# Attention for pairs of heads over 512 tokens, beside the projections of the same tile

**Trace summary.** How to read it: one execution, slowest core, us unless ns; L and a number is a source line. 1 busy time by engine, 2 the same in 40 slices (tenths; PEclk the granted TensorE clock), 3 DMA queues, 4 the chain that set the end, 5 groups by cost and what they waited for, 6 DMA issues and landing times.

```text
span 872.2 us, 15703 instructions; the slowest of 8 cores (828.4 to 872.2 us)
## 1 busy us (share of the span) xinstructions
PE 659.6 (76%) x4531; PEld 298.1 (34%) x4607; DVE 479.1 (55%) x655; ACT 301.2 (35%) x531; POOL 275.3 (32%) x317
## 2 busy tenths in 40 slices
PE   2858664589796979878698997779999995754462
PEld 1323221234343434333343443334344442321220
DVE  6439981245856375586545658653466553543432
ACT  3334330264342353344144433414543433211100
POOL 2111230113515134152322505323144253544310
PEclk9988987799998999999799999979999998766687
DMA  8998999867666676675766758567466676135321
GB/s 201 222 219 185 175 288 168 166 165 206 134 195 176 171 206 163 174 190 131 174 159 187 183 157 182 136 133 199 135 198 152 154 173 118 58 70 110 86 84 40
DMA packets 144554, 140.08 MB, mean 161 GB/s; under 512 B 90622, under 2 KB 107444, under 8 KB 144336
## 3 DMA queue, kind: packets, MB, share of 16 engines
q1 hardware_dynamic: 130512, 109.87, 49.0%
q0 software_dynamic: 13952, 29.12, 18.4%
HBM read 107.39 MB, written 23.25 MB: 150 GB/s over the span
## 4 chain that ended last, share of the span: by engine, by line
PE 43%; DMA 16%; DVE 15%; issue 12%; ACT 6%; SPq 5%; POOL 2%; DVEq 1%; ACTq 0%; POOLq 0%
PE pRG L381 14%; PE pRG L423 6%; PE pA L563 6%; PE pB L550 6%; DMA s_rb<-rscr 5%; PE pRG L550 3%; PE pRG L563 2%; SPq L1495 2%; DMA wscr<-s_w 2%; DMA s_w<-wcat 2%; DMA dscr<-s_d 2%; DVE s_lnx L894 1%; ACT L664 1%; DVE s_ktil L1038 1%; DVE s_x L958 1%
## 5 line engine op out<-in xcount | busy, mean ns | idle before, releaser
L381 PE MATMUL pRG<-s_lnxT,s_w 128*128 128x512 bf16 x1241 | 303.1, 394 | 56.8 <-DMA s_w<-wcat 21.1
L381 PEld LDWEIGHTS pRG<-s_lnxT,s_w 128*128 128x128 bf16 x1280 | 124.9, 100 | 218.0 <-issue 85.4
L423 PE MATMUL pRG<-s_pre,s_d 128*128 128x512 bf16 x459 | 118.4, 391 | 20.2 <-DVE s_pre L943 15.3
L1357 POOL DMA_DIRECT2D rscr<-s_ssb x40 | 22.8, 573 | 230.5 <-ACT s_ssb L793 230.5
L714 ACT ACTIVATE s_post<-pRG 128x512 bf16<-128x512 f32 x120 | 69.2, 594 | 69.9 <-PE pRG L423 69.5
L943 DVE CAST s_pre<-pRG 128x512 bf16<-128x512 f32 x70 | 47.6, 687 | 47.5 <-PE pRG L381 47.3
L423 PEld LDWEIGHTS pRG<-s_pre,s_d 128*128 128x128 bf16 x480 | 42.4, 99 | 69.1 <-issue 26.5
L699 ACT CAST s_pre<-pRG 128x512 bf16<-128x512 f32 x50 | 29.3, 586 | 97.3 <-PE pRG L381 97.1
L563 PE MATMUL pA<-s_wbig,s_ln2T 128*128 128x512 bf16 x236 | 55.8, 388 | 9.0 <-DMA s_ln2T<-s_ln 8.8
L1320 POOL TENSOR_SCALAR_AFFINE_SELECT s_dsb<-s_dsb 128x1024 bf16<-128x1024 bf16 x36 | 44.0, 1224 | 55.0 <-ACT s_dsb L778 54.8
L732 ACT ACTIVATE s_zT<-pRG 128x512 bf16<-128x512 f32 x40 | 23.8, 597 | 101.4 <-PE pRG L381 97.8
(11 more groups left out here) (150 smaller groups left out, 887.0 us busy)
## 6 DMA issues: line engine op xcount, KB each, us to landing
s_w<-wscr SPq DMA_DIRECT2D x128, 256.0 KB, 3.8
s_d<-dscr SPq DMA_DIRECT2D x96, 128.0 KB, 4.2
s_x<-x SPq DMA_DIRECT2D x22, 512.0 KB, 6.4
s_rb<-rscr POOLq DMA_DIRECT2D x40, 256.0 KB, 5.6
y<-s_x SPq DMA_DIRECT2D x20, 512.0 KB, 2.9
s_xa<-x SPq DMA_DIRECT2D x18, 512.0 KB, 6.2
s_w<-wcat POOLq DMA_DIRECT2D x32, 256.0 KB, 7.3
wscr<-s_w SPq DMA_DIRECT2D x32, 256.0 KB, 7.5
```

Of the source, the lines that this page charges most:

```text
L381: ins = pe.matmul(ps, wr[i % NW][:, dc * 128:(dc + 1) * 128], lnxT[u % 2][:, dc, :], start=(dc == 0), stop=(dc == 7))
L423: ins = pe.matmul(ps, dr[i % ND][:, tap * 128:(tap + 1) * 128], pre[:, j, tap:tap + 512], start=(tap == 0), stop=(tap == 3))
```

**Old kernel.**

| | before |
|---|---|
| time, median of 3 runs | 895.18 us |
| lowest and highest run | 871.95 and 910.89 us |
| the profiled execution's own time | 873.75 us |
| its span (slowest core, core 2) | 872.2 us |
| span of the even cores 0, 2, 4, 6 | 862.7, 872.2, 865.5, 866.7 us |
| span of the odd cores 1, 3, 5, 7 | 848.8, 841.7, 828.4, 840.9 us |
| PE (TensorE) busy | 659.6 us (76%), 4531 matmuls |
| DVE (VectorE) busy | 479.1 us (55%) |
| ACT (ScalarE) busy | 301.2 us (35%) |
| POOL (GpSimd) busy | 275.3 us (32%) |
| DMA | 140.08 MB, mean 161 GB/s |

**Computes.**

```python
x = x + attn(layernorm(x)); x = x + ffn(layernorm(x))

# attn
mixed = silu(causal_conv4(x @ W_qkv.T)); q, k, v = split(mixed)     # 3 x 1024 channels
z = x @ W_z.T; beta = sigmoid(x @ W_b.T)
g = -exp(A_log) * softplus(x @ W_a.T + dt_bias)
q = l2norm(q) * HD ** -0.5; k = l2norm(k)
for t in tokens:                                                     # per head
    S = S * exp(g[t]) + outer(k[t], v[t] * beta[t]); o[t] = q[t] @ S
out = o * rsqrt(mean(o * o) + 1e-6) * silu(z)
return out @ W_out.T

# ffn: W_real, W_imag (512 x 512) are unfolded from two small factors
out_real = x_real @ W_real.T - x_imag @ W_imag.T + bias_real
out_imag = x_real @ W_imag.T + x_imag @ W_real.T + bias_imag
```

**Modification.** The attention is cut another way: a unit of work is now one pair of heads over the four chunks of a tile, not 16 heads over one chunk. An own tile projects its eight K blocks first and then goes through four periods; each projects and convolves V, Q and Z of two pairs and does the attention of the two pairs of the period before. The last two pairs (6, 7) of a tile run among the K projections of the next tile, its out projection in the next tile's period 0, and its feed-forward in periods 2 and 3. After the last tile only pairs 6 and 7, the out projection and the feed-forward are left. Further parts:

- PSUM: a ring of four banks serves projections, convolutions, out projection and feed-forward; one pair of banks `pA` is shared by the decay, scores and norm sums, and one bank `pO` by state and output. A new use of either waits until the old one is read.
- The state is carried over the four chunks by four dependent VectorE operations per pair (`chain`), in place of one GpSimd decay and one VectorE addition per chunk for all heads.
- The norm sums of two pairs are spread over all 128 rows by the matmul itself, so `rscr` and its loads go.
- The 24 diagonal weights stay in SBUF, so `dscr` and its loads go.
- The exponents of the decay are loaded per pair (three small loads each).
- The weight buffers go from five to six.

The core of the diff:

```diff
     pRG = es.enter_context(nc.psum_tensor("pRG", [128, 2048], F32))[:]
-    pR = [pRG[:, 512 * i:512 * i + 512] for i in range(3)]
-    pG = pRG[:, 1536:2048]
+    pR = [pRG[:, 512 * i:512 * i + 512] for i in range(4)]
+    pG = es.enter_context(nc.psum_tensor("pG", [128, 512], F32))[:]
     pA = es.enter_context(nc.psum_tensor("pA", [128, 1024], F32))[:]
-    pB = es.enter_context(nc.psum_tensor("pB", [128, 1024], F32))[:]
-    pAb = pA.bitcast(BF16)
+    pO = es.enter_context(nc.psum_tensor("pO", [128, 512], F32))[:]
...
-        def ring(freed_by):
-
-            k = ring_at[0] % 3
+        ring_free = [None] * 4
+        a_free = [None]
+
+        def ring(key, name, val):
+
+
+            k = ring_at[0] % 4
             ring_at[0] += 1
-            for name, val in ring_free[k]:
-                pe.wait_ge(sem(name), val)
-            ring_free[k] = freed_by
+            p.bank[key] = k
+            if ring_free[k]:
+                pe.wait_ge(sem(ring_free[k][0]), ring_free[k][1])
+            ring_free[k] = (name, val)
             return pR[k]
 
-        def banks(pr, freed_by):
-            for name, val in free[pr]:
-                pe.wait_ge(sem(name), val)
-            free[pr] = freed_by
-            return pair[pr]
+        def both(name, val):
+
+            if a_free[0]:
+                pe.wait_ge(sem(a_free[0][0]), a_free[0][1])
+            a_free[0] = (name, val)
...
+        def decay(u, i):
+            k = 8 * p.o(u) + i
+            pe.wait_ge(sem(f"mv{k % 2}"), 32 * (k // 2 + 1))
+            pe.wait_ge(sem(f"st{k % 2}"), 16 * (k // 2 + 1))
+            both("a_dexp", k + 1)
+            m4 = mv[k % 2].rearrange("k (r c t) -> k c r t", r=2, c=4)
+            for c in range(4):
+                ins = pe.matmul(pA[:, c * 256:(c + 1) * 256], st[k % 2][:, chunk(c)], m4[:, c],
+                                start=(c % 2 == 0), stop=(c % 2 == 1))
...
+        def qk(u, i):
+            k = 8 * p.o(u) + i
+            pe.wait_ge(sem("a_silu"), p.silu(u, Q_ + i))
...
+        def state(u, i):
+            a = 8 * u + i
+            pe.wait_ge(sem(f"vturn{a % NR}"), 16 * (a // NR + 1))
+            pe.wait_ge(sem("v_kt"), a + 1)
+            if a > 0:
+                if i > 0 and p.own(u) or i == 0 and p.own(u - 1):
+                    pe.wait_ge(sem("v_og"), a - 8 * NPRE)
+                else:
+                    pe.wait_ge(sem("v_chain"), 4 * a)
+            for c in range(4):
...
+        def attend(u, i):
+            k, a = 8 * p.o(u) + i, 8 * u + i
+            pe.wait_ge(sem("v_p"), k + 1)
+            pe.wait_ge(sem("v_qt"), k // 2 + 1)
+            pe.wait_ge(sem("v_sb"), k + 1)
+            if u > 0:
...
+            both("a_r", 2 * g + 1)
+            for e in range(2):
+                pe.matmul(pA[:, e * 512:(e + 1) * 512], bones, osq[e], start=True, stop=False)
+                ins = pe.matmul(pA[:, e * 512:(e + 1) * 512], bonesq, qsq[:, e, :],
+                                start=False, stop=True)
...
+        def outproj(u, c):
+            for hf in range(2):
+                out_part(u, c, hf, out_bank(u, c, hf), 0, 8)
...
-        free["C"] = ring_free[0] + ring_free[1]
-        free["D"] = ring_free[2] + [("v_gam", NT)]
-        for n in range(N0, N0 + 4):
-            g = n + 4 * NPRE
-            more = n < N0 + 3
-            if n == N0:
-                decay(n, 0)
-                decay(n, 1)
-                qk(n, 0)
-                qk(n, 1)
-            attend(n, "C")
-            state(g, "D")
-            if more:
-                decay(n + 1, 0)
-            outproj(n - 1, "C")
-            if more:
-                decay(n + 1, 1)
-                qk(n + 1, 0)
-            ffn(n - 2, "D")
-            if more:
-                qk(n + 1, 1)
-        ffn(N0 + 2, "D")
-        outproj(N0 + 3, "C")
-        ffn(N0 + 3, "A")
...
+        for u in range(NT):
+            late = u - 1 if p.own(u - 1) else None
+            gates_ab(u)
+            proj(u, K_)
+            if late is not None:
+                sums(late, 2)
+                decay(late, 6)
+            proj(u, K_ + 1)
+            if late is not None:
+                decay(late, 7)
+            elif u > 0:
...
+            if late is not None:
+                qk(late, 6)
+            elif u > 0:
...
+            ksum(u, 0)
+            if late is not None:
+                state(late, 6)
+                qk(late, 7)
+            elif u > 0:
+                state(u - 1, 7)
...
+            if late is not None:
+                attend(late, 6)
+            proj(u, K_ + 5)
...
+            for k in range(4):
+                a, b = 2 * k, 2 * k + 1
+                if k >= 2:
+                    sums(u, k - 2)
+                proj(u, V_ + a)
+                if k == 0:
+                    ksum(u, 6)
+                    ksum(u, 7)
+                else:
+                    decay(u, a - 2)
+                proj(u, Q_ + a)
+                if k > 0:
+                    decay(u, b - 2)
+                conv(u, V_ + a)
+                proj(u, Z_ + a)
+                if k == 0:
+                    gates_turn(u)
+                else:
+                    qk(u, a - 2)
+                conv(u, Q_ + a)
+                if k == 0 and late is not None:
+                    outproj(late, 0)
+                proj(u, V_ + b)
+                if k > 0:
+                    state(u, a - 2)
+                    qk(u, b - 2)
+                if k == 0 and late is not None:
+                    outproj(late, 1)
+                proj(u, Q_ + b)
+                conv(u, V_ + b)
+                if k > 0:
+                    attend(u, a - 2)
+                if k == 0 and late is not None:
+                    outproj(late, 2)
+                if k >= 2 and late is not None:
+                    ffn(late, 2 * k - 4)
+                proj(u, Z_ + b)
+                if k > 0:
+                    state(u, b - 2)
+                conv(u, Q_ + b)
+                if k > 0:
+                    attend(u, b - 2)
+                if k == 0 and late is not None:
+                    outproj(late, 3)
+                if k >= 2 and late is not None:
+                    ffn(late, 2 * k - 3)
+
+        u = NT - 1
+        sums(u, 2)
+        decay(u, 6)
+        decay(u, 7)
+        parts = [(c, hf, out_bank(u, c, hf)) for c in range(2) for hf in range(2)]
+        for c, hf, ps in parts:
+            out_part(u, c, hf, ps, 0, 4)
+        qk(u, 6)
+        state(u, 6)
+        qk(u, 7)
+        attend(u, 6)
+        for c, hf, ps in parts:
+            out_part(u, c, hf, ps, 4, 6)
+        state(u, 7)
+        attend(u, 7)
+        sums(u, 3)
+        for c, hf, ps in parts:
+            out_part(u, c, hf, ps, 6, 8)
+        outproj(u, 2)
+        ffn(u, 0)
+        outproj(u, 3)
+        ffn(u, 1)
+        ffn(u, 2)
+        ffn(u, 3)
...
+        def norms(u, k):
+            g = 4 * p.o(u) + k
+            act.wait_ge(sem("pe_ss"), g + 1)
+            if g > 0:
+                act.wait_ge(sem("v_gated"), g)
+            act.activation(out=rr, in_=pA, func=AF.Ln, scale=1.0 / 64,
                            bias=EPS11).then_inc(sem("a_r"), 1)
...
+            if a > 0:
+                dve.wait_ge(sem("v_chain"), 4 * a)
+            for c in range(4):
+                if c > 0:
+                    dve.wait_ge(sem("v_chain"), 4 * a + c)
+                dve.scalar_tensor_tensor(
+                    out=S_f[:, i, :] if c == 3 else Sx[a % 2][:, c, :],
+                    in0=S_f[:, i, :] if c == 0 else Sx[a % 2][:, c - 1, :],
+                    scalar=gam[u % 2][:, 8 * c + i:8 * c + i + 1],
+                    in1=pO[:, c * 64:(c + 1) * 64], op0=ALU.mult,
+                    op1=ALU.add).then_inc(sem("v_chain"), 1)
+            if p.own(u):
+                dve.wait_ge(sem("v_chain"), 4 * a + 3)
+                if k >= 2:
+                    dve.wait_ge(sem("pe_attend"), k - 1)
+                dve.tensor_copy(out=Sb[k % 2], in_=Sx[a % 2]).then_inc(sem("v_sb"), 1)
...
+            pool.wait_ge(sem("akeep"), 16 * (o + 1))
+            for par in range(2):
+                pool.dma_start(out=mv[k % 2][0:3, par * 512:(par + 1) * 512]
+                               .rearrange("s (c t) -> s c t", c=4),
+                               in_=ascr[o, 0][:, 2 * i + par].rearrange("c s t -> s c t")
+                               ).then_inc(sem(f"mv{k % 2}"), 16)
+            pool.wait_ge(sem("tkeep"), 16 * (o + 1))
+            pool.dma_start(out=st[k % 2][3:9, :].rearrange("q (c t) -> q c t", c=4),
+                           in_=ascr[o, 1][:, 2 * i:2 * i + 2].rearrange("c h s t -> (h s) c t")
+                           ).then_inc(sem(f"st{k % 2}"), 16)
...
-        def r_load(n):
-            pool.wait_ge(sem("rkeep0"), 16 * (n + 1))
-            pool.wait_ge(sem("rkeep1"), 16 * (n + 1))
-            if n > 0:
-                pool.wait_ge(sem("v_gated"), n)
-            for par in range(2):
```

(170 more changed lines are left out.)

1767 lines of the change are left out of this document (836 added, 931 removed).

**Effect.** Run time went up by 5.6%.

The changed kernel is slower. Its median is 925.88 us (913.35 to 973.86, 15 runs) against 873.68 us (869.34 to 912.59, 15 runs) for the kernel before on the same chip. The ratio is 1.0565, with a 95% interval of 1.0524 to 1.0605; it, every later ratio and every median by core leave out the slow runs (one die at a lower clock, or over 1.5% above the fastest), so the plain medians lie a little further apart. The profiled execution took 919.04 us.

A forecast was written before the change was run, and what follows sets the result against it. Even cores end last, bounded by transfers in the first tile, PE in later tiles, and a serial last stage with waits. 152 + 4 x 145 + 60 = 792 us, plus 13, gives 805 us, range 762 to 862.

The forecast's parts named there:

- an allowance: Whole kernel: 13 us added to the 792 us sum, because the median of before lies 21 us above its profiled run.
- The later tiles keep their matmuls: Four later tiles of an even core: same matmuls, more VectorE work, some waits added and some saved; 145 us each, from 143.6.
- VectorE's added work: Later tiles: 15 us added for the chain and the halo copies, to VectorE busy for 84 to 89 of 140 us.
- keeps 152 us: First tile of an even core: six pairs shift in where PE has room, so it still takes 152 us.
- Its transfer bound: First tile before the change: bounded by transfers, DMA share 1.02 while PE is busy for 96 of 145 us.
- The tail, 140 to 60 us: After the last projection: six of eight pairs move up into the last tile's projections, leaving 60 us in place of 140.
- 35 us of matmuls: Last stage: about 35 us of its estimated 60 us are matmuls, the rest handoffs.
- The even cores end last: Whole kernel: even cores set the end, so the sum follows their three stages: first tile, four later tiles, last stage.
- The rival, 25 us of waits in each own tile and 905 us: Own tiles: shared buffer and single output bank serialize pairs; 25 us more each, 100 over four, about 905; slower had 0.11.

**Why the prediction was wrong.**

**The main cause of the loss is the order of the small matmuls in the attend step, together with, on the odd cores, the hand-offs in the tiles that are only passed over.** With 128-row and 64-row matmuls run in two groups of eight in place of two by two in turn, and nothing else changed, the even cores fell from about 907 to 866 us, level with the kernel before, and the ratio from 1.0565 to 1.0289. With a second bank for the state and an earlier layer norm in the passed-over tiles, and nothing else, the odd cores fell from about 914 to 880 us while the even ones stayed; the ratio was 1.0472. With both the ratio was 0.9986 (0.9959 to 1.0012): the two are the whole loss of the kernel's time. Each alone leaves the other kind of core to set the end.

They are not the whole miss. The sum was 152 us for the first tile, 4 x 145 = 580 for the later ones and 60 for the tail, 792 us, and 805 with an allowance. An even core (core 0) measured 173.2, 653.8 and 78.7 us, 905.7 in all, and with both causes undone 169.9, 617.2 and 79.6 us, 866.7 in all.

**"The later tiles keep their matmuls", 145 us each: wrong, the largest error.** The four tiles took 172.8, 163.7, 167.0 and 150.3 us, against 145.0, 149.1, 150.6 and 133.1 before. The number of matmuls hardly changed, their price did: PE's busy time in these tiles rose by 56.8 us of the 76.0. An attend step took 1.47 us with rows changing at every second matmul and 0.75 us grouped, on an even core 40 times. The order stood in the loop of the new function, and the prediction costed its matmuls by number alone. The Trainium skill, "TensorEngine Tiling (Array Packing)", section Key Properties, says that "Changing tiling mode (not just tile) drains the TensorE". The trace agrees, as far as time goes: the step has 9 changes in place of 3, counted with those at its ends, and is 0.72 us longer, about 0.1 us a change. The rest of this term is no question of the order: with both causes undone the four tiles still took 617.2 us, 39 us more than before. VectorE's added work was not the error: it came to 11.5 us a tile, where 15 were reckoned.

**The first tile "keeps 152 us" because PE has room there: wrong by 21 us.** The tile ended at 173.2 us in place of 152.2. Its transfer bound did go, the DMA share fell from 1.04 to 0.83, but PE stood for 41.4 us as before (40.3), now mostly for VectorE (16.6 us for the decayed scores, 10.4 for the input of a convolution, 6.7 for the copied state), and the moved pairs added 19.6 us of PE time. PE's idle time took no work in: the moved work brought waits of its own.

**The tail, 140 to 60 us: the mechanism was right, the size a little off.** It measured 78.7 us in place of 142.2, a gain of 63.5 of the 80. PE was busy for 50.1 us of it, where 35 us of matmuls were reckoned.

**"The even cores end last": no longer true.** The sum was made on the even cores alone. The odd cores, 23 to 44 us ahead of the slowest even one before, lost 45 to 63 us in the passed-over tiles. These tiles have no attention output, so the new order has nothing to overlap there; they got a single bank for the state and four dependent operations per pair. TensorE stood for that bank for 28.3 us in four of these tiles on core 5, and for transposed v and the transposed input for 18.4 and 12.9 us.

**The rival, 25 us of waits in each own tile and 905 us, named nearly the even cores' time, but not the mechanism.** The waits exist: TensorE stood 52.7 us for the decayed scores and 35.6 us for the copied state on core 0. Yet PE's idle time in the four later tiles rose by 19.2 us only, not 100, since waits of the kernel before went away; and the same two waits, 48.3 and 35.6 us, were there in the kernel that took 0.9986 of the time before.

**GpSimd's hold on VectorE was the strongest other suspect, and is mostly an old cost.** A six-column copy of VectorE took 7.38 us beside GpSimd's bias addition, and PE stood 8.33 us for what came after. The Trainium skill, "SBUF — State Buffer", section Who interferes with whom, says that the two engines share a port pair under an exclusive lock. The trace agrees in that the copy ends with GpSimd's additions, and that without them the longest such copy took 3.25 us; that it was this lock is not shown. Leaving the addition out took 33 us from the even cores of the changed kernel and 24 us from those of the one before, so some 9 us of it may be new.

**Why nothing was won even with both undone.** On core 0 the tail is 62.6 us shorter there and the five tiles 55.2 us longer than on core 2 of the kernel before (147.4, 160.0, 159.2, 157.8 and 140.2 us). PE's busy time is 674.9 us against 655.5, with the projections 19.5 us and the norm sums at least 8 us dearer, and TensorE still waits for VectorE between the steps of a pair. The work of the tail came to run in tiles where PE was already busy for 86% of the time. Part of the projections' cost is the clock: after a wait of 6.69 us eight of them took 3.39 us at a granted clock of 0.50, the lower of the two levels, in place of 1.89. On the four even cores 85 to 115 of some 1,260 recorded projections took 0.6 us or more each in place of 0.38, and 64 to 96 in the kernel before. That is some 9 us, an estimate from the medians (113 and 69) at 0.21 us each. What the waits themselves cost is not settled, since no run took them away alone. Nor was it tried what the 20 us of the passed-over tiles that didn't come back hang on (the mean of the four odd cores); transposed v (18.1 us on core 5) is the longest wait that is left.

**What to carry to other kernels.**

Price a moved group of matmuls by the order in which its shapes follow one another, not by their number: here one loop in place of two doubled the step. Make the sum for every kind of core, also for the one that has slack and does none of the work that the change is for. When work is moved out of a tail, ask of the place that it goes to whether the limiting engine is idle there or waits for something that the moved work waits for too.

**What was not expected of the hardware.**

- Changing between matmuls of 128 and of 64 rows cost about 0.1 us each time: sixteen small matmuls took 1.47 us with rows changing after every two, and 0.75 us in two groups.
- A VectorE copy of 128 x 6 elements took 7.38 us beside a run of GpSimd operations (descriptors for small loads, a product of 1.90 us, two additions of 4.19 us together): it was held through several of them, not through one.
- Taking away one wait of a serial order gave nothing: the bank's wait of 28.3 us gone, the transposed input's grew from 12.9 to 23.3 us, and the five passed-over tiles took 345 to 354 us on the odd cores in place of 347 to 353. With the next tile's layer norm earlier as well they took 313 to 319 us.
